# One-source compares, joined copies, and a second layer with the samples on the partitions

### Which function is being tuned?

```python
e = jnp.stack([tbl_0[ids[:, 0]], ..., tbl_31[ids[:, 31]]], axis=1)   # [2048, 32, 256]
dots = jnp.einsum('bnd,bmd->bnm', e, e)[:, iu, ju]                    # i < j: 496 a sample
h = jnp.concatenate([dots, dense_ctx], axis=1)                        # [2048, 512]
h = jnp.maximum(h @ W_top1 + b_top1, 0.0)
h = jnp.maximum(h @ W_top2 + b_top2, 0.0)
y = h @ W_top3
```

### What was edited?

- A compare reads one tensor and a column of scalars (`tensor_scalar`) where it read two broadcast tensors: 8 instructions of 128 elements for each table where there were 4 of 256. `row_of` becomes 32-bit float for it.
- Where the two gathers of a pair are neighbours in the same samples, one copy of 128x512 places both.
- Layer 2 takes `h1` as the stationary and `w2` as the moving operand: 4 products with 256 columns for a tile where there were 8 with 128. Its result has the samples on the partitions.
- Layer 3 leaves TensorE and the second relu leaves ScalarE: VectorE adds the bias in one instruction, and in a second one takes the relu, multiplies with `w3` and sums along the row. `b2` and `w3` are loaded broadcast to all partitions; `y` has a column for each tile and is stored as one float from each partition.
- At the end, layer 2 of the last tile but one comes after the last products, and its layer 3 comes after VectorE's last copies into `wide`; before, both were ahead of them.
- The lists of spans are built by a function of the number of picked tables; the numbers are the same as before (`PICKED` is 0 and then 15 times 5). `base` is laid out for all gathers and loaded in two parts.

```diff
-LAYER3_AT = 7
 PLAIN_LAYER1_AT = [9, 10, 11, 12]
-PLAIN_LAYER2_AT = 13
...
-        base = sb("base", [P, NGF + NGT], I32)
+        base = sb("base", [P, NG], I32)
...
-        row_of = sb("row_of", [P, VT], U16)
+        row_of = sb("row_of", [P, VT])
         hot = sb("hot", [P, 2, VT, P], BF16)
...
-        b2_sb = sb("b2_sb", [P, NB2])
-        w3_sb = sb("w3_sb", [P, NB2])
+        b2_sb = sb("b2_sb", [P, H2])
+        w3_sb = sb("w3_sb", [P, H2])
         h1 = sb("h1", [P, KH, P])
-        h2 = sb("h2", [P, NB2, P])
-        y = sb("y", [1, 2, P])
+        h2 = sb("h2", [P, H2])
+        h2_by_w3 = sb("h2_by_w3", [P, H2])
+        y = sb("y", [P, NT])
...
         def place_pair(copy, q):
 
-            for a, g in enumerate(gathers_of(q)):
+            def place(a, g, count):
                 t = tile_of(g)
-                s0, f0, ns, nf = spans_of(t)[g - first_gather(t)]
-                b0 = t % 2 * P + s0
-                src = tr_ps[:, q % TR_SLOTS, a, :, :].rearrange("p h (s f) -> p h s f", f=nf)
-                last = copy(xt[:, :, b0:b0 + ns, f0:f0 + nf], src)
+                s0, f0, ns, nf = SPANS[t][g - STARTS[t]]
+                here = xt[:, :, t % 2 * P + s0:t % 2 * P + s0 + ns, f0:f0 + count * nf]
+                src = tr_ps[:, q % TR_SLOTS, a:a + count, :, :].rearrange("p a h (s f) -> p a h s f", f=nf)
+                return copy(here.rearrange("p h s (a f) -> p a h s f", f=nf), src)
+
+            first, second = gathers_of(q)[0], gathers_of(q)[-1]
+            t, u = tile_of(first), tile_of(second)
+            one, two = SPANS[t][first - STARTS[t]], SPANS[u][second - STARTS[u]]
+            if t == u and (one[0], one[1] + one[3], one[2], one[3]) == two:
+                return place(0, first, 2)
+            last = place(0, first, 1)
+            if second != first:
+                last = place(1, second, 1)
             return last
...
-            sp.dma_start(b2_sb[:, :], b2).then_inc(consts_loaded, 16)
-            sp.dma_start(w3_sb[:, :], w3).then_inc(consts_loaded, 16)
+            sp.dma_start(b2_sb[:, :], b2.broadcast_to([P, H2])).then_inc(consts_loaded, 16)
+            sp.dma_start(w3_sb[:, :], w3.broadcast_to([P, H2])).then_inc(consts_loaded, 16)
...
+                    sp.wait_ge(y_made, t - 1)
+                    sp.dma_start(out_by_tile[:, t - 2:t - 1], y[:, t - 2:t - 1]).then_inc(out_stored[t % 2], 16)
...
-                        pe.wait_ge(y_copied, t)
+                        pe.wait_ge(layer2_biased, t)
...
             def layer2(t):
                 pe.wait_ge(h1_ready, t + 1)
-                for b in range(NB2):
-                    for k in range(KH):
-                        last = nc.tensor.matmul(mlp_ps[:, b, :], w2_sb[:, k, b * P:(b + 1) * P],
-                                                h1[:, k, :], start=(k == 0), stop=(k == KH - 1))
+                for k in range(KH):
+                    last = nc.tensor.matmul(mlp_ps[:, 0:2, :], h1[:, k, :], w2_sb[:, k, :],
+                                            start=(k == 0), stop=(k == KH - 1))
                 last.then_inc(layer2_done, 1)
-
-            def layer3(t):
-                pe.wait_ge(h2_ready, t + 1)
-                for b in range(NB2):
-                    last = nc.tensor.matmul(mlp_ps[:, 2, :], w3_sb[:, b:b + 1].to_broadcast([P, P]),
-                                            h2[:, b, :], start=(b == 0), stop=(b == NB2 - 1))
-                last.then_inc(layer3_done, 1)
...
-                        if i == LAYER3_AT:
-                            layer3(t - 2)
                     if t == LAST and i in PLAIN_LAYER1_AT:
                         plain_layer1(t - 1, PLAIN_LAYER1_AT.index(i))
-                    if t == LAST and i == PLAIN_LAYER2_AT:
-                        layer2(t - 1)
-            layer3(LAST - 1)
             for due in shares_due(NQ):
                 multiply(*due)
+            layer2(LAST - 1)
             for b in range(KH):
                 plain_layer1(LAST, b)
             layer2(LAST)
-            layer3(LAST)
...
-                for v in range(0, VT, VT // HOT_CUTS):
-                    last = nc.vector.tensor_tensor(
-                        hot[:, n % 2, v:v + VT // HOT_CUTS, :],
-                        want[:, t % 2, f, :].unsqueeze(1).to_broadcast([P, VT // HOT_CUTS, P]),
-                        row_of[:, v:v + VT // HOT_CUTS].unsqueeze(2).to_broadcast([P, VT // HOT_CUTS, P]),
-                        ALU.is_equal)
+                for v in range(VT):
+                    last = nc.vector.tensor_scalar(hot[:, n % 2, v, :], want[:, t % 2, f, :], row_of[:, v:v + 1], None,
+                                                   ALU.is_equal)
                 last.then_inc(hot_made, 1)
...
-            def copy_y(t):
-                dve.wait_ge(layer3_done, t + 1)
-                if t >= 2:
-                    dve.wait_ge(out_stored[t % 2], t // 2 * 16)
-                nc.vector.tensor_copy(y[:, t % 2, :], mlp_ps[0:1, 2, :]).then_inc(y_copied, 1)
+            def layer3(t):
+                dve.wait_ge(layer2_done, t + 1)
+                if t == 0:
+                    dve.wait_ge(consts_loaded, 80)
+                if t > 0:
+                    dve.wait_ge(y_made, t)
+                nc.vector.tensor_tensor(h2[:, :], mlp_ps[:, 0:2, :].rearrange("p a n -> p (a n)"), b2_sb[:, :],
+                                        ALU.add).then_inc(layer2_biased, 1)
+                dve.wait_ge(layer2_biased, t + 1)
+                nc.vector.scalar_tensor_tensor(out=h2_by_w3[:, :], in0=h2[:, :], scalar=0.0, in1=w3_sb[:, :],
+                                               op0=ALU.max, op1=ALU.mult, accum_out=y[:, t:t + 1]).then_inc(y_made, 1)
...
-                    if t >= 2 and i == LAYER3_AT + 1:
-                        copy_y(t - 2)
-            copy_y(LAST - 1)
+                    if t >= 2 and i == LAYER2_AT + 2:
+                        layer3(t - 2)
             for unit in units_done(NQ - 2):
                 copy_dots(*unit, 1)
             for unit in units_done(NQ - 1) + units_done(NQ):
                 copy_dots(*unit, 0)
                 copy_dots(*unit, 1)
-            copy_y(LAST)
+            layer3(LAST - 1)
+            layer3(LAST)
...
-            def relu2(t):
-                act.wait_ge(layer2_done, t + 1)
-                for b in range(NB2):
-                    last = nc.scalar.activation(h2[:, b, :], mlp_ps[:, b, :], ACT.Relu, bias=b2_sb[:, b:b + 1])
-                last.then_inc(h2_ready, 1)
...
-                    if t >= 2 and i == LAYER2_AT + 1:
-                        relu2(t - 2)
...
-            relu2(LAST - 1)
...
-            relu2(LAST)
```

More of the change, by code:

```diff
@@ L24 @@
 VT = 8
-G = NF - K
 FG = 4
@@ L28, with spans @@
 PARTS = 3
[L29 to L33, removed]
+PICKED = [0] + 15 * [5]
+def spans(picked):
+    here = NF - picked
+    wide = [(0, f, P, 1) for f in range(here % FG)]
+    return wide + [(s0, f0, P // FG, FG) for s0 in range(0, P, P // FG) for f0 in range(here % FG, here, FG)]
+SPANS = [spans(picked) for picked in PICKED]
+STARTS = [sum(len(one) for one in SPANS[:t]) for t in range(len(SPANS) + 1)]
+NG = STARTS[-1]
+NQ = -(-NG // PAIR)
 RING = 20
@@ L42 @@
 HOT_LEAD = 3
-HOT_CUTS = 4
 SPLIT_AT = [0, 3, 6, 9, 12]
 FIRST_PICK_AT = [3, 6, 9, 12, 15]
-PICK_AT = [4, 6, 8, 10, 12]
+PICK_AT = {4: [4, 6, 9, 11], 5: [4, 6, 8, 10, 12]}
 LAYER1_AT = {0: [0], 1: [1], 2: [2, 3]}
 LAYER2_AT = 5
-LAYER3_AT = 7
 PLAIN_LAYER1_AT = [9, 10, 11, 12]
-PLAIN_LAYER2_AT = 13
 def dlrm_tower(
@@ L75, in dlrm_tower, with picks_of @@
     KH = H1 // P
-    NB2 = H2 // P
     NT = B // P
-    NG = NGF + (NT - 1) * NGT
-    NQ = -(-NG // PAIR)
     LAST = NT - 1
[L81 to L85, removed]
+    assert DH == 2 and DENSE == HALF and HALF == 16 and KH == 4 and H2 == 2 * P and SS == P // FG
+    assert RING % (2 * PAIR) == 0 and len(FIRST_PICK_AT) == len(SPLIT_AT) == K == max(PICKED) == PICKED[1] and len(PICKED) == NT
     def first_gather(t):
-        return NGF + (t - 1) * NGT if t else 0
+        return STARTS[t]
     def tile_of(g):
-        return 1 + (g - NGF) // NGT if g >= NGF else 0
+        return max(t for t in range(NT) if STARTS[t] <= g)
+    def picks_of(t):
+        return range(K - PICKED[t], K)
     def gathers_of(q):
@@ L102, in last_pair @@
     def last_pair(t, s):
-        return max(first_gather(t) + n for n, (s0, _, ns, _) in enumerate(spans_of(t))
+        return max(first_gather(t) + n for n, (s0, _, ns, _) in enumerate(SPANS[t])
                    if s0 < (s + 1) * SS and s0 + ns > s * SS) // PAIR
@@ L136, in picks_due @@
     def picks_due(t, i):
-        at = PICK_AT if t else FIRST_PICK_AT
-        return [(t + 1, at.index(i))] if t + 1 < NT and i in at else []
+        if t + 1 == NT:
+            return []
+        at = PICK_AT[PICKED[t + 1]] if t else FIRST_PICK_AT
+        return [(t + 1, picks_of(t + 1)[at.index(i)])] if i in at else []
```

(59 more changed lines are left out.)

### What did one profiled run look like?

The page is one execution under the profiler, slowest core; times in us unless marked ns, Lnnn a source line. Parts: engine busy times, 40 slices in busy tenths (PEclk is TensorE's granted clock), DMA queues, the critical chain, the costliest instruction groups (busy, mean ns, idle before and its releaser), DMA issues.

```text
span 607.1 us, 30153 instructions
## 1 busy us (share of the span) xinstructions
PE 553.7 (91%) x13562; PEld 508.8 (84%) x13562; DVE 320.4 (53%) x878; ACT 277.6 (46%) x730; POOL 436.4 (72%) x444
## 2 busy tenths in 40 slices
PE   1766999999998999999999999999999899998877
PEld 1766889889897999989898989989898798987767
DVE  2988525555472554646464555637375463543440
ACT  2765425454451544545353544536254452534461
POOL 6777777777777777777777777777777777777500
PEclk9989889999898999999999999999999999999998
DMA  6785343443434334343433434343433434337300
GB/s 167 238 294 152 99 121 106 108 121 99 120 102 122 107 102 118 109 121 99 121 107 111 119 102 119 105 122 108 108 107 111 118 100 121 106 107 246 87 4 0
DMA packets 30692, 71.87 MB, mean 118 GB/s; under 512 B 10546, under 2 KB 15044, under 8 KB 30308
## 3 DMA queue, kind: packets, MB, share of 16 engines
q0 software_dynamic: 20976, 57.31, 33.0%
q1 hardware_dynamic: 9444, 12.61, 7.2%
q10 hardware_dynamic: 144, 0.03, 0.0%
HBM read 69.04 MB, written 0.01 MB: 114 GB/s over the span
## 4 chain that ended last, share of the span: by engine, by line
PE 86%; issue 6%; POOL 4%; DVE 2%; DMA 1%; ACT 1%; ACTq 0%; DVEq 0%
PE pick_ps L374 34%; PE gram_ps L357 18%; PE tr_ps L336 16%; PE mlp_ps L389 9%; PE mlp_ps L408 5%; POOL emb L322 4%; PE mlp_ps L400 3%; PE mlp_ps L415 2%; DMA emb<-tables,rows 1%; DVE wide L257 0%; ACT h L561 0%; DVE rest L482 0%; DMA base<-table_base 0%; DVE hot L469 0%; DVE parts L484 0%
## 5 line engine op out<-in xcount | busy, mean ns | idle before, releaser
L322 POOL DMA_INDIRECT emb<-tables,rows x437 | 435.6, 997 | 134.6 <-issue 127.7
L374 PE MATMUL pick_ps<-hot,parts 128*128 128x128 bf16 x3600 | 226.5, 224 | 7.2 <-DVE hot L469 4.3
L374 PEld LDWEIGHTS pick_ps<-hot,parts 128*128 128x128 bf16 x3600 | 214.0, 100 | 13.0 <-issue 9.9
L241 DVE COPY xt<-tr_ps 128x256 f32<-128x256 f32 x219 | 87.1, 448 | 213.5 <-PE tr_ps L336 209.3
L336 PE MATMUL tr_ps<-ident,emb 128*128 128x128 f32 x874 | 133.9, 281 | 22.3 <-DMA emb<-tables,rows 12.3
L357 PEld LDWEIGHTS gram_ps<-xt 128*32 128x32 f32 x8192 | 99.4, 110 | 46.7 <-issue 41.2
L357 PE MATMUL gram_ps<-xt 128*32 128x32 f32 x8192 | 124.4, 200 | 15.1 <-issue 11.9
L548 ACT COPY xt<-pick_ps 128x256 f32<-128x256 f32 x75 | 46.6, 622 | 182.2 <-PE pick_ps L374 166.0
L469 DVE TENSOR_TENSOR hot<-want,row_of 128x256 bf16<-128x256 uint16 x300 | 106.8, 417 | 39.8 <-PE pick_ps L374 35.8
L241 ACT COPY xt<-tr_ps 128x256 f32<-128x256 f32 x218 | 84.7, 459 | 85.8 <-PE tr_ps L336 80.5
L336 PEld LDWEIGHTS tr_ps<-ident,emb 128*128 128x128 f32 x874 | 98.6, 144 | 25.8 <-issue 24.0
(11 more groups left out here) (21 smaller groups left out, 109.5 us busy)
## 6 DMA issues: line engine op xcount, KB each, us to landing
emb<-tables,rows POOLq DMA_INDIRECT x437
stage<-picked SPq DMA_DIRECT2D x10, 512.0 KB
want<-picked_ids SPq DMA_DIRECT2D x15, 160.0 KB
parts<-w_last SPq DMA_DIRECT2D x1, 2048.0 KB
w_sb<-w SPq DMA_DIRECT2D x1, 1024.0 KB
w_sb<-w SPq DMA_DIRECT2D x1, 512.0 KB
out<-y SPq DMA_DIRECT2D x16, 0.5 KB
dots<-low SPq DMA_DIRECT2D x14, 7.5 KB
```

The lines of the kernel that those rows point to most:

```text
L241: last = copy(xt[:, :, b0:b0 + ns, f0:f0 + nf], src)
L322: nc.gpsimd.indirect_dma_start(out=emb[:, g % RING, :], out_offset=None, in_=tables, in_offset=bass.IndirectOffsetOnAxis(ap=rows[:, g:g + ...
L374: last = nc.tensor.matmul(pick_ps[:, h, :], parts[:, i, f, v, h * P:(h + 1) * P], hot[:, n % 2, v, :], start=(v == 0 and i == 0), stop=(v ...
```

### How long did it take before?

| what | value |
| --- | --- |
| time, median of three | 600.77 us |
| profiled execution: its own time, its span | 608.91 us, 607.1 us |
| TensorE matmul busy | 553.7 us, 91% |
| GpSimd, VectorE, ScalarE busy | 436.4, 320.4, 277.6 us |
| TensorE's share of the chain that ended last | 86% |
| VectorE compares, L469: count, busy, mean of one | 300, 106.8 us, 417 ns |
| VectorE copies of 128x256 from PSUM, L241: count, busy, mean | 219, 87.1 us, 448 ns |
| layer 3 on TensorE, L415: count, busy | 64, 11.6 us |

### What was predicted before the run?

The prediction took TensorE to bound the kernel where the change acts. Its terms summed to 15.3 us, plus 1 or 2 us possible in the first 60 us: 600.8 - 16.8 = 584 us, range 577 to 592 us.

### Faster or slower?

Run time went up by 8.8%.

The changed kernel took 661.16 us, the median of four runs (650.87 to 671.01), beside 600.58 us for the kernel before: slower, ratio 1.0882 with a 95% interval from 1.079 to 1.0974. The ratio is lower than that of the medians because it compares fast runs alone and leaves out two slower ones of the changed kernel (662.18 and 671.01 us). The profiled execution took 660.15 us, with a span of 658.4 us.

What follows compares the result with a forecast made beforehand.

Steps and rivals of the forecast that it cites:

- Only TensorE's list counts in the middle: Middle stretch of 100 us: TensorE is busy for 98.35 us, so only work leaving its list was said to count.
- Layer 3 and layer 2, 10.9 us in 14 tiles: TensorE, middle tiles: layer 3's 0.68 us a tile goes, 9.5 us; layer 2's halved instruction count saves 0.1 us each, 1.4 us.
- 3.7 us for the copies that no longer wait: At the end, VectorE's copies into `wide` wait only for the last products: 3.7 of 5.0 us expected back.
- 0.7 us for the last tile: Last tile: 1.64 us of relu, layer 3 and copy traded for two VectorE instructions of about 0.9 us, saving 0.7 us.
- The first 60 us: Start of the kernel: shorter VectorE work may give 1 or 2 us more.
- The way to a slower kernel that was named: 600 compares at 417 ns each add about 140 us to VectorE; TensorE waits; about 615 us; slower by over 1%: 0.03.

### Why was the prediction wrong?

**Main cause: the store of y, which the prediction put at nothing.** The sum counted what leaves TensorE's list and what the layers cost on VectorE. It had no term for the store: y now lies on 128 partitions, so each tile's store writes 128 pieces of 4 bytes to HBM where it wrote one row of 512 bytes. With 15 of the 16 stores left out the changed kernel took 599.36 us and not 661.16 us; with 12 such stores added, and their waits, the old kernel went from 602.03 to 651.86 us. Each store costs 3.7 to 3.9 us, though SyncE, which issues it, is nowhere in the chain that ended last. The cost arises elsewhere: behind such a store gather packets take up to 6.73 us (1.45 us before), a load of instructions up to 5.24 us (1.65 us), TensorE stops in the midst of products that wait for nothing, and comes back at the lower level of its clock. Over twelve tiles, 51 us longer than with one store left, 32 us are stops of TensorE and 19 us are slower work.

The Trainium skill, "DMA: Bandwidth & Descriptors", section Specifications, says that a transfer under 512 B makes the DMA engine read, modify and write. The runs agree as far as the size matters: 512 bytes in a row cost nothing that shows, and the pieces of 4 bytes do; they don't show what the engine does inside. The Trainium skill, "DMA: Bandwidth & Descriptors", section "Why small descriptors are slow (HBM only)", says that transfers from SBUF to SBUF are spared the penalty of small pieces. The run that moved the same 128 floats within SBUF and then stored a row agrees, in that it shows no loss: 595.18 us.

**Only TensorE's list counts in the middle: the step that failed.** TensorE was the bound, and VectorE's shorter compares and joined copies are worth nothing that shows by themselves (ratio 0.9987 for these alone). From TensorE being busy for 98.35 of 100 us the prediction concluded that only what leaves its list counts there. But a full engine can also be stopped from outside its list, by instructions that do not arrive, and a store on another engine's queue did that.

**Layer 3 and layer 2, 10.9 us in 14 tiles: the terms are right, the saving is not.** Layer 3's 0.68 us a tile is gone and layer 2 has 1.73 us for 1.79 us. Yet the tile's period, 35.35 us before, is 34.95 us with one store left, 35.31 us with y turned into a row inside SBUF before its store, and 35.09 us with y turned and the old compares and copies; 0.78 us less was forecast with these two terms. Of this 0.04 to 0.4 us a tile came, 0.5 to 5.6 us in 14 tiles. In the first two of these runs the products of samples take longer: 7.73 and 8.02 us a tile for 7.45 us before, each counted until the next instruction starts, the mean of the same 12 tiles. But they also take 7.75 us with the new compares and copies alone, where layer 3 still is on TensorE, so it is not shown that the layers bring this. 64 short products in a row run with gaps for which the profile gives no releaser. Why so little came is open.

**The end, 3.7 us for the copies that no longer wait and 0.7 us for the last tile: near in number, in part by luck.** From the relu of layer 1 of the last tile but one to VectorE's last instruction it took 22.4 us before and 17.1 us in the changed kernel: 5.3 us for 4.4. But the part that was priced, up to the start of the last tile's layer 1, went from 8.33 to 5.61 us: 2.7 us and not 3.7. The copies begin 3.9 us earlier in the chain and then take 1.1 us longer. Another 1.65 us came from a term that the sum did not have: layer 1 of the last tile took 7.40 us at a granted clock of 1.00, and 9.05 us at 0.81 before. The last tile's trade brought 0.9 us; the added bias and the product with `w3` take 0.44 and 0.42 us, as the 0.9 us of the sum. The changed kernel itself loses this again: it waits 7.3 us for its last store, 0.8 us before.

**The first 60 us, 1 or 2 us from shorter VectorE work: not shown.** TensorE was busy for 35.09 us of them before and for 37.03 us with y turned, so it was some 2 us further on. With the compares and copies alone it was busy for 36.40 us, but that kernel took 603.97 us, 0.9987 (0.9951 to 1.0023) of the kernel before.

**The way to a slower kernel that was named, 417 ns for each of 600 compares: wrong.** The 600 compares were busy for 107.7 us and the 300 before for 106.8 us. They are no dearer in all, and no cheaper either, so the compares were no source of gain.

**In sum.** With y turned in SBUF before its store, the change is worth 0.9873 (0.984 to 0.9905), some 7 us, and not 17 us; the layers by themselves, with y turned, measured 598.18 us, 0.9922 of the kernel before. The store turned that into a loss of 0.088.

### What carries over to other kernels?

When a layout moves a result from one partition to 128, price its store too: 128 pieces of 4 bytes to HBM cost 3.7 to 3.9 us a time here, on engines that never touched y. Turning the column into a row inside SBUF first cost nothing that shows in the middle, and about 1.9 us once, at the end, where nothing else was left to do. In a profile look for it in the queues that did not change: the same packets and bytes with a larger share of the DMA engines, and stops of a full engine with "issue" as their end in a run of instructions without a wait. And time cut from a full engine's list need not come back at its full length: of 0.78 us a tile 0.04 to 0.4 us came here.

### What did the runs show of the hardware?

A DMA can slow a compute engine with which it shares no data. In one stop of 5.75 us a load of 16 KB of instructions took 5.24 us, and TensorE went on 1.4 us after its end; in another, of 4.24 us from 281.6 us, a load took 2.87 us, from 280.9 us on. The Trainium skill, "Runtime: NRT & Kernel Launch", section "Instruction fetch mechanics", says that the sequencer fetches 16 KiB blocks over a DMA queue of its own and that this is mostly hidden. The profile's rows agree on the blocks (106 packets, 1.74 MB); here the fetch was not hidden.

Counting TensorE's instructions in the trace ties most long stops to these loads. The changed kernel has 27,170 records of TensorE (weight loads, products, waits) and 106 loads: 256 instructions a load. In all seven traces, instruction 193 + 256 k, counted from the first record, begins 1.19 us or more after the end of load k, while the instruction just ahead of it has begun up to 4.55 us before that end. So that instruction is the first that needs its load. Of the eleven stops of over 1 us in the changed kernel between 120 and 635 us, 26.6 us together, seven with 18.7 us stand just ahead of such an instruction; in the kernel before there are two between 120 and 580 us, both at such a place. Four of the seven end 1.3 to 1.5 us after the load. In the other three, like that from 203.5 to 205.5 us, the load had ended over 3 us before TensorE went on; why is open, and so is the cause of the four stops at other places, that from 281.6 us among them.

How the store holds up the others is not shown either. Its pieces are short in the records: no packet of 4 bytes on its queue takes over 0.05 us. Yet the last store of the changed kernel, with no gather beside it, is waited for 7.3 us.

In the stretch from 367 to 370 us, after 5 us in which TensorE was busy for 1.46 us, the granted clock was 0.50, and eight instructions of layer 1 took near 2 us in place of 1.09 us; a stop costs more than its length.
